# Swin window attention with another order of work on the engines and four score buffers

**Trace summary.** The page is one execution under the profiler, slowest core; times in us unless marked ns, Lnnn a source line. Parts: engine busy times, 40 slices in busy tenths (PEclk is TensorE's granted clock), DMA queues, the critical chain, the costliest instruction groups (busy, mean ns, idle before and its releaser), DMA issues.

```text
span 876.9 us, 18822 instructions; the slowest of 8 cores (868.1 to 876.9 us)
## 1 busy us (share of the span) xinstructions
PE 759.3 (87%) x7331; PEld 429.6 (49%) x7331; DVE 505.6 (58%) x867; ACT 561.3 (64%) x1044; POOL 335.3 (38%) x338
## 2 busy tenths in 40 slices
PE   6979888669798885898989899989989997899994
PEld 3536555423465553354844574476348433533442
DVE  4457878524677884357573674558265746363431
ACT  1367776557577673766777677766767776366662
POOL 2067778300777882021520060034005100255663
PEclk9989999969899998899999999999999998799997
DMA  3150000000001001001000000000000000355882
GB/s 80 19 173 14 17 23 21 21 9 1 1 15 25 17 23 24 1 1 50 1 1 1 1 1 1 1 1 1 2 0 2 1 1 0 81 129 112 158 157 44
DMA packets 34556, 26.98 MB, mean 31 GB/s; under 512 B 23381, under 2 KB 32213, under 8 KB 34310
## 3 DMA queue, kind: packets, MB, share of 16 engines
q1 hardware_dynamic: 34078, 25.70, 13.6%
q10 hardware_dynamic: 392, 0.09, 0.1%
HBM read 23.01 MB, written 2.21 MB: 29 GB/s over the span
## 4 chain that ended last, share of the span: by engine, by line
PE 58%; DVE 14%; ACT 8%; issue 6%; POOL 6%; SPq 3%; DMA 3%; POOLq 0%; ACTq 0%; DVEq 0%
PE bank L228 8%; PE bank L389 8%; PE bank L380 7%; PE bank L1638 4%; PE bank L1647 3%; PE bank L1212 3%; POOL ssb L923 3%; DVE ssb L869 3%; DVE osb L901 3%; PE bank L1126 2%; PE bank L1223 2%; PE bank L1201 2%; PE bank L761 2%; PE bank L1343 2%; DVE smax L875 2%
## 5 line engine op out<-in xcount | busy, mean ns | idle before, releaser
L923 POOL TENSOR_TENSOR ssb<-ssb,smax 128x784 f32<-128x784 f32 x64 | 97.3, 1520 | 50.6 <-DVE smax L875 50.5
L247 ACT ACTIVATE rs<-bank,rows 128x396 f32<-128x396 f32 (+1 forms) x128 | 74.6, 589 | 55.1 <-PE bank L228 51.1
L228 PE MATMUL bank<-KS,spread 128*128 128x396 f32 (+1 forms) x240 | 102.6, 554 | 8.1 <-ACT KS L241 2.8
L1303 POOL TENSOR_TENSOR qs<-raw,qm 99x512 f32<-99x512 f32 x16 | 17.2, 1075 | 205.0 <-DVE qm L1273 205.0
L1705 ACT ACTIVATE hid<-bank,mv 128x396 f32<-128x396 f32 x128 | 65.2, 592 | 34.2 <-PE bank L1638 34.2
L806 ACT ACTIVATE ssb<-ssb 128x784 f32<-128x784 f32 x64 | 56.0, 876 | 43.3 <-POOL ssb L923 42.8
L380 PE MATMUL bank<-XN,w1p 64*128 64x396 f32 (+1 forms) x384 | 75.8, 520 | 5.8 <-ACT hid L409 3.5
L1726 DVE SCALAR_TENSOR_TENSOR pos<-bank,mv,KS 128x396 f32<-128x396 f32 x64 | 40.0, 629 | 68.5 <-PE bank L1647 55.3
L409 ACT ACTIVATE hid<-bank,lv 128x396 f32<-128x396 f32 x128 | 63.3, 610 | 21.8 <-PE bank L380 21.7
L228 PEld LDWEIGHTS bank<-KS,spread 128*128 128x128 f32 x240 | 45.4, 207 | 60.3 <-issue 20.3
L1740 POOL TENSOR_TENSOR pos<-pos 128x396 f32<-128x396 f32 x56 | 57.4, 1025 | 37.7 <-DVE pos L1726 32.8
(11 more groups left out here) (214 smaller groups left out, 1532.1 us busy)
## 6 DMA issues: line engine op xcount, KB each, us to landing
KS<-moe_weights SPq DMA_DIRECT2D x128, 99.0 KB, 4.4
rspread<-swin_reciprocals SPq DMA_DIRECT2D x128, 24.5 KB
lw<-in_lin_w SPq DMA_DIRECT2D x4, 512.0 KB, 8.4
pos<-in_positions SPq DMA_DIRECT2D x1, 1584.0 KB, 9.6
out<-raw SPq DMA_DIRECT2D x14, 99.0 KB
tw<-in_tok_w SPq DMA_DIRECT2D x2, 512.0 KB, 4.4
totals<-oraw SPq DMA_DIRECT2D x64, 6.1 KB
rel<-in_rpb_rev SPq DMA_DIRECT2D x49, 3.1 KB, 2.4
```

What stands on the lines that cost most here:

```text
L228: pe.matmul(banks[var_banks[k % NV]][:, 0:width], spread[:, :], square_of(k), start=True, stop=True).then_inc(s_var, 1)
L247: act.activation(rs[:, (it * CH + k) % RS, 0:width], banks[var_banks[k % NV]][:, 0:width], ACT.Abs_reciprocal_sqrt, bias=eps).then_inc(s_r ...
L923: pool.tensor_tensor(sv, sv, smax[:, i % 3, :].unsqueeze(2).broadcast_to([P, 2 * HEADS, WIN]), ALU.subtract).then_inc(sa["sub"], 1)
```

**Old kernel.**

| | before |
|---|---|
| time, median of 3 | 879.61 us |
| the profiled execution's own time | 879.35 us |
| its span (slowest core) | 876.9 us |
| cores, shortest and longest span | 868.1 and 876.9 us |
| TensorE busy | 759.3 us (87%) |
| VectorE busy | 505.6 us (58%) |
| ScalarE busy | 561.3 us (64%) |
| GpSimd busy | 335.3 us (38%) |
| maximum subtraction L923, all 64 units | 97.3 us, 1520 ns each |
| exponential L806 | 56.0 us, 876 ns each |
| row maximum L875 | 62.1 us, 970 ns each |

**Reference program.**

```python
WS = 7; C = 64; NH = 8; HD = 8; N = 49          # 8 x 8 windows of 49 tokens per image
qkv = (xw @ qkv_w.T + qkv_b)                    # xw: layer norm, cut into windows
attn = einsum('bhnd,bhmd->bhnm', q * SCALE, k) + rpb[rpi]   # + mask in the shifted block
attn = softmax(attn, axis=-1)
o = einsum('bhnm,bhmd->bhnd', attn, v).reshape(B_, N, C)
x = shortcut + window_reverse(o @ proj_w.T + proj_b)
```

**Patch.** The loop gets one more slot: transposes, eviction and value product of a unit come one slot later (the transposes 3 slots after the scores, the value product 4), and the reciprocal, the multiplication and the projection of a strip one slot later too. The score and maximum tiles get 4 buffers in place of 3, the transposed probabilities and the values 3 in place of 2. Inside a slot TensorE now has scores, projections of queries, values or keys, transposes, value product, output projection; before, the value product stood ahead of the transposes and the values, and queries and keys behind them. Keys are made before queries, and keys, values and queries of the next strip stand in slots 0, 1 and 3, and 2 of four. On ScalarE the exponential moves from the front of the slot to its end. On VectorE the reciprocal stands ahead of the copy of the slot. The bank-0 waits follow the new order. The three squares that ScalarE makes for the next layer norm are in slots UNITS + 2, + 3 and + 5.

```diff
-            ssb = sbt("ssb", [P, 3, 2 * HEADS, C])
-            smax = sbt("smax", [P, 3, 2 * HEADS])
-            probT = sbt("probT", [P, 2, 2 * TPU])
-            vb = sbt("vb", [P, 2, 4, 2, HEADS // 2, QUAD])
+            ssb = sbt("ssb", [P, 4, 2 * HEADS, C])
+            smax = sbt("smax", [P, 4, 2 * HEADS])
+            probT = sbt("probT", [P, 3, 2 * TPU])
+            vb = sbt("vb", [P, 3, 4, 2, HEADS // 2, QUAD])
...
-                SLOTS = UNITS + 8
+                SLOTS = UNITS + 9
                 score_banks = psum[:, 1:5, 0:TWOQ * WIN]
                 prob_banks = psum[:, 5:7, :].rearrange("p h (x n) -> p h x n", n=C)[:, :, :, 0:WIN]
 
+                LN2_ACT_AT = {UNITS + 2: 4, UNITS + 3: 5, UNITS + 5: 6}
+
+                def keys_at(i):
+                    return i // UPS + 1 if i % UPS == 0 and i // UPS + 1 < NW else None
+
+                def values_at(i):
+                    return i // 2 if i % 2 == 1 and 0 <= i < UNITS else None
+
                 def queries_at(i):
-                    return i // UPS + 1 if i % UPS == 0 and i // UPS + 1 < NW else None
-
-                def keys_at(i):
-                    return i // UPS + 1 if i % UPS == 1 and i // UPS + 1 < NW else None
-
-                def values_at(i):
-                    return i // 2 if i % 2 == 0 and 0 <= i < UNITS else None
+                    return i // UPS + 1 if i % UPS == 2 and i // UPS + 1 < NW else None
 
                 def projection_at(i):
-                    s, r = divmod(i - 11, UPS)
+                    s, r = divmod(i - 12, UPS)
                     return s if r == 0 and 0 <= s < NW else None
 
                 def values_bank_free(pe, i):
 
-                    if i % UPS == 0 and i >= 12:
-                        pe.wait_ge(sa["pev"], at("pev", NW, (i - 12) // UPS))
-                    elif i % UPS == 2 and i // UPS + 1 < NW:
+                    if i % UPS == 1 and i >= 13:
+                        pe.wait_ge(sa["pev"], at("pev", NW, (i - 13) // UPS))
+                    elif i % UPS == 1:
                         pe.wait_ge(sa["kev"], at("kev", NW, i // UPS + 1))
-                    elif i:
+                    elif i // UPS + 1 < NW:
+                        pe.wait_ge(sa["qev"], at("qev", NW, i // UPS + 1))
+                    else:
+                        pe.wait_ge(sa["vev"], at("vev", UNITS // 2, i // 2 - 1))
+
+                def projection_bank_free(pe, i):
+
+                    if i // UPS + 1 < NW:
+                        pe.wait_ge(sa["kev"], at("kev", NW, i // UPS + 1))
+                    elif i <= UNITS:
                         pe.wait_ge(sa["vev"], at("vev", UNITS // 2, i // 2 - 1))
                     else:
-                        pe.wait_ge(sa["kev"], at("kev", NW, 0))
+                        pe.wait_ge(sa["pev"], at("pev", NW, (i - 16) // UPS))
 
                 @block.tensor
                 def _(pe):
...
+                        s = queries_at(i)
+                        if s is not None:
+                            if s == 0:
+                                pe.wait_ge(sa["kev"], at("kev", NW, 0))
+                            else:
+                                pe.wait_ge(sa["vev"], at("vev", UNITS // 2, i // 2 - 1))
+                            pe.matmul(banks[0][:, 0:STRIP], tw[:, it, TW["q"]:TW["q"] + P],
+                                      XN[:, s * STRIP:(s + 1) * STRIP], start=True, stop=True).then_inc(sa["q"], 1)
+                        m = values_at(i)
+                        if m is not None:
+                            values_bank_free(pe, i)
+                            for n in range(4):
+                                a = (4 * m + n) * WIN
+                                for e in range(2):
+                                    last = pe.matmul(banks[0][e * C:(e + 1) * C, n * C:(n + 1) * C], XN[:, a:a + C],
+                                                     tw[:, it, TW["v"] + e * C:TW["v"] + (e + 1) * C],
+                                                     start=True, stop=True)
+                            last.then_inc(sa["v"], 1)
+                        s = keys_at(i)
+                        if s is not None:
+                            if s == 0:
+                                pe.wait_ge(s_xn, norms * CH + 1)
+                            elif s == 1:
+                                pe.wait_ge(sa["qev"], at("qev", NW, 0))
+                            else:
+                                pe.wait_ge(sa["vev"], at("vev", UNITS // 2, i // 2 - 1))
+                            pe.matmul(banks[0][:, 0:STRIP], tw[:, it, TW["k"]:TW["k"] + P],
+                                      XN[:, s * STRIP:(s + 1) * STRIP], start=True, stop=True).then_inc(sa["k"], 1)
                         u = i - 3
+                        if 0 <= u < UNITS:
+                            pe.wait_ge(sa["exp"], at("exp", UNITS, u))
+                            if u >= 1:
+                                pe.wait_ge(sa["tev"], at("tev", UNITS, u - 1))
+                            for h in range(2):
+                                for j in range(HEADS // 2):
+                                    last = pe.transpose(banks[5 + h][:, j * P:(j + 1) * P],
+                                                        ssb[:, u % 4, 2 * (4 * h + j):2 * (4 * h + j) + 2, :],
+                                                        ident[:, :])
+                            last.then_inc(sa["t"], 1)
+                        u = i - 4
                         if 0 <= u < UNITS:
                             pe.wait_ge(sa["tev"], at("tev", UNITS, u))
                             pe.wait_ge(sa["vev"], at("vev", UNITS // 2, u // 2))
@@ -738,58 +788,21 @@
                                         a = (h * 4 + j) * 2 * WIN + w * WIN
                                         o = (h * 2 + w) * WIN
                                         last = pe.matmul(banks[7][j * QUAD:(j + 1) * QUAD, o:o + WIN],
-                                                         vb[:, u // 2 % 2, u % 2 * 2 + w, h, j, :],
-                                                         probT[:, u % 2, a:a + WIN], start=True, stop=True)
+                                                         vb[:, u // 2 % 3, u % 2 * 2 + w, h, j, :],
+                                                         probT[:, u % 3, a:a + WIN], start=True, stop=True)
                             last.then_inc(sa["av"], 1)
-                        m = values_at(i)
-                        if m is not None:
...
                         s = projection_at(i)
                         if s is not None:
                             pe.wait_ge(sa["nrm"], at("nrm", NW, s))
-                            if i - 1 < UNITS:
-                                pe.wait_ge(sa["vev"], at("vev", UNITS // 2, (i - 1) // 2))
-                            else:
-                                pe.wait_ge(sa["pev"], at("pev", NW, s - 1))
+                            projection_bank_free(pe, i)
                             for h in range(2):
                                 last = pe.matmul(banks[0][h * C:(h + 1) * C, 0:STRIP], tw[:, it, TW["p"]:TW["p"] + C],
                                                  osb[:, h, :], start=True, stop=True)
                             last.then_inc(sa["pj"], 1)
-                        if i in (UNITS + 2, UNITS + 3):
+                        if i in (UNITS + 3, UNITS + 4):
...
                     for i in range(-UPS, SLOTS):
-                        u = i - 1
-                        if 0 <= u < UNITS:
-                            act.wait_ge(sa["sub"], at("sub", UNITS, u))
-                            sv = ssb[:, u % 3, :, 0:WIN]
-                            act.activation(sv, sv, ACT.Exp).then_inc(sa["exp"], 1)
-                        if i == UNITS + 1:
-                            act.activation(junk[:, :], junk[:, :], ACT.Abs_reciprocal_sqrt)
+                        s = keys_at(i)
+                        if s is not None:
+                            act.wait_ge(sa["k"], at("k", NW, s))
+                            if s >= 2:
+                                act.wait_ge(sa["kbd"], at("kbd", UNITS, UPS * (s - 1) - 1))
+                            act.activation(ksb[:, s % 2, :], banks[0][:, 0:STRIP], ACT.Identity,
+                                           bias=tv[:, it, TV["k"]:TV["k"] + 1]).then_inc(sa["kev"], 1)
                         m = values_at(i)
                         if m is not None:
                             act.wait_ge(sa["v"], at("v", UNITS // 2, m))
-                            if m >= 2:
-                                act.wait_ge(sa["av"], at("av", UNITS, 2 * m - 3))
+                            if m >= 3:
+                                act.wait_ge(sa["av"], at("av", UNITS, 2 * m - 5))
                             for e in range(2):
                                 r = slice(e * C, (e + 1) * C)
-                                o = vb[r, m % 2, :, :, :, e * HD:(e + 1) * HD]
```

(75 more changed lines are left out.)

**After the run.** Faster: a run takes 2.8% less time than it did.

The change is faster by more than was forecast. The two undisturbed runs took 854.45 and 854.61 us, against a median of 879.92 us before. The ratio is given as 0.972 (95% interval 0.9704 to 0.9737), which is 24.6 us less; the medians differ by 25.4 us.

A forecast was written before the change was run, and what follows sets the result against it. The prediction took in-order engines waiting in turn as the bound, with TensorE's 11.85 us as floor. Per block, 8 us plus 1 less 4 gave 5, cut to 4; both blocks 8 us, hence 871.6 us, range 865 to 878.5.

The forecast's parts named there:

- The period is set by engines that wait in turn for each other, and no engine is full: Main loop: a 13.73 us period comes from in-order engines waiting in turn; the busiest, TensorE, works 11.85 us of it.
- One more slot, and one more buffer for each, let the waits overlap: Main loop: an extra slot and buffers between stages overlap waits, saving 1.4 us in each of about 5.5 periods.
- The floor is TensorE's 11.85 us; I expect 12.3: Main loop: the period falls from 13.73 us towards TensorE's busy time of 11.85 us, but only to 12.3 us.
- VectorE's two long pieces: Main loop: multiplication and the wait for the reciprocal's totals still stall TensorE now and then, hence 12.3, not 11.85 us.
- 1 us more in the first slots: Start of a block: the first slots save an estimated 1 us more, besides the loop's 8 us a block.
- The last reciprocal but one comes 4 us later: End of a block: this reciprocal comes about 6.2 us after the last addition instead of 2.15, a loss of 4 us.
- What follows is unchanged: End of a block: everything after the reciprocal of the last strip but one takes as long as before.
- The cut: Whole block: the gain of about 5 us is lowered to 4 us for order waits that can't be seen.
- The way to the other side: Loop and end: period stays 13.7 us, later gather loses 4 us a block, giving 888 us; slower overall had chance 0.09.

**Why the prediction was right in direction and too small.**

**The cause of the 24.6 us.** TensorE is the engine with the most work in this loop (35.56 us in 41.2), and before the change it stood still three times in each period of four slots: 0.83 us for ScalarE's eviction of the transposes, 0.6 us for its eviction of the values out of bank 0, and 0.45 us for VectorE's copy, 1.88 us together. The changed orders took nearly all of these waits away, so that it is busy 34.98 of 35.50 us and a period takes 11.9 us, not 13.73. The changed orders also shortened the start of a block by 4.0 and 4.5 us. No single part did it all. One was tried alone, the bank-0 schedule, by which keys, values and queries stand in slots of their own: put into the kernel of before it took 864.63 us (ratio 0.9835), 14.5 us of the gain. Taken out of the changed kernel, each part cost 11 to 21 us: without the extra slot it took 868.23 us, with the exponential back at the front of ScalarE's slot 865.55 us, with the old bank-0 schedule 868.87 us, and with the value product back ahead of the transposes on TensorE 875.71 us, against 854.5 us with all. The new place of the value product alone on the kernel of before was not tried, nor the new place of the reciprocal by itself. ScalarE's eviction of the transposes (0.83 us) and its evictions of bank 0 are short; what cost time was how soon behind the matmul their user stood. The Trainium skill, "PSUM — Partial Sum Buffer", section "Engine vs sequencer instructions", says that the queues of ScalarE, VectorE and GpSimd are strictly first in, first out, and that matmuls start and complete in program order; the traces agree: with the value product first, TensorE waited 0.41 us for an eviction before it took up the values and transposes behind.

**"The period is set by engines that wait in turn for each other, and no engine is full": right.** The waits that the traces name are these, and they went.

**"One more slot, and one more buffer for each, let the waits overlap": this step failed.** I credited the extra slot and the buffers with the gain, and gave the order inside the slots nothing, except as the danger that bank 0 might keep the period where it was. With the extra slot, the buffers and TensorE's new place of the value product, but the old bank-0 schedule and the exponential at the front, the kernel took 906.52 us, slower than before. The bank-0 schedule alone, with no extra slot and no buffer, gave 14.5 us. The extra slot pays only when the orders are right too.

**"The floor is TensorE's 11.85 us; I expect 12.3": the period came out near the floor, and the size of the rest was wrong.** The measured period is 11.9 us. It lies so near 11.85 partly by chance: TensorE's own busy time fell a little too, to 11.66 us a period (mean of 8 cores), and 0.2 us of waits are left. I left 0.45 us a period for VectorE's two long pieces. They stayed (VectorE waits up to 2.0 us for the totals), but hardly any of it reached TensorE: it waited for VectorE on some cores only, 0.3 to 0.7 us at a time. The 21 slots after the first ten gave 10.6 us a block, not 8.

**"1 us more in the first slots": 4.0 and 4.5 us.** This is the term that was furthest off. The first two slots of before hold values, queries and keys in bank 0, each behind the eviction of the one ahead. In one core's timeline VectorE's second addition of the bias, which needs the second scores, comes 4.47 us after the first before, and 2.48 us after. The first slots have no stages of earlier units to fill such waits. The bank-0 schedule alone gave 2.95 us of the 4.0 in the first block and 2.7 us of the 4.5 in the second; what gave the rest was not taken apart.

**"The last reciprocal but one comes 4 us later": right.** Counted from VectorE's last addition of the bias it came at 6.3 us, not 2.15, so 4.1 and 4.2 us later. With the extra slot undone it was back at 2.28 us. The copy that feeds its gather stands in the slot of the last addition.

**"What follows is unchanged": wrong, because the path was another.** From there to the last multiplication took 2.6 us less in the first block and 1.1 us less in the second. I had the end of a block go through the reciprocal of the last strip but one. It goes through the last gather of totals, which needs both the last copy and a free DMA queue. Before, on nearly every core the copy came last: the queue was free at 8.5 and 7.3 us after the last addition (first and second block, mean of 8 cores), the copy was made at 9.3 and 8.8 us, and the gather started at 9.4 and 8.8 us. After, the queue came last: copy at 10.7 and 10.8 us, queue free at 11.4 and 11.9 us, gather at 11.5 and 11.9 us. So the gather moved by 2.0 and 3.1 us and not by 4, since the later reciprocal was partly paid for by a queue that had waited for the copy anyway. From the start of the gather to the last multiplication it took 11.3 and 10.7 us before, 10.8 and 10.7 us after. The end thus lost 1.5 and 3.1 us a block, where I had 4.

**The sum.** I had 8 + 1 - 4 = 5 us a block, cut to 4 for waits that I could not see. Measured: 10.6 + 4.3 - 4.2 + 1.8 = 12.5 us (means of both blocks). The cut had no row behind it, and no wait of its kind showed up. Over both blocks that is 25 us where I had 8.

**The way to the other side.** I priced a period left at 13.7 us by bank 0 and the reciprocal, with a later gather, at 888 us. It didn't come, but something like it exists. The extra slot with the old bank-0 schedule and the exponential at the front took 906.52 us, ratio 1.0306. Its period is 14.5 us where the granted clock is 1.00, and longer (15.75 us in one period) where it fell to 0.89. ScalarE then waits for GpSimd with an eviction behind it, and TensorE waits 2.0 us for this eviction. For the buffers as such, only this is known: with the bank-0 schedule and ScalarE's order but without the extra slot they add nothing (period 12.8 us, against 12.7 with the schedule alone). The buffers alone on the kernel of before were not tried.

**What to carry to other kernels.**

In a software pipeline over in-order engines, list for each engine what stands between the making of a thing and its use, and compare that with the latency of the stage in between. The eviction of the transposes needs 0.83 us, and one position of a matmul block in TensorE's order decided 1.26 us of a period of 12. Put an operation that may wait (here the exponential, which waits for GpSimd) behind the evictions that the bottleneck engine needs, and give a bank that several stages share one user per slot. When one engine is nearly full in the loop and the change takes its waits away by order, price the period near that engine's own busy time (11.85 us here before, and 11.9 us measured), price the fill separately, and look at the drain, the end of the loop, for the slot that the extra depth moves to the end.

**What the runs showed of the hardware.**

VectorE's multiplication L901 (128x784, two inputs in SBUF) took 2.24 us in nearly every strip of the loop of before and 0.97 us at its end, where GpSimd was idle. The timelines show one waiting for the other to end, not both slowed. Kernel before, VectorE and then GpSimd (start, duration):

```profile
116.56 2.24 DVE L901 TENSOR_TENSOR osb<-oraw,rspread 128x784 f32<-128x784 f32 x1
```

```profile
116.46 1.52 POOL L923 TENSOR_TENSOR ssb<-ssb,smax 128x784 f32<-128x784 f32 x1 [0.36 <-DVE smax L875]
117.93 1.57 POOL L917 TENSOR_TENSOR kbd<-ksb,headmask 128x392 f32<-128x392 f32 x1
```

GpSimd's subtraction began first and kept its 1.52 us. The multiplication ended 0.82 us after it, and the next GpSimd operation, 0.84 us elsewhere, took 1.57 us and ended 0.70 us after the multiplication. After the change the order is sometimes the other way, and the other engine pays. VectorE, then GpSimd, core 5:

```profile
112.82 1.10 DVE L916 TENSOR_TENSOR osb<-oraw,rspread 128x784 f32<-128x784 f32 x1
```

```profile
113.04 2.26 POOL L938 TENSOR_TENSOR ssb<-ssb,smax 128x784 f32<-128x784 f32 x1
```

The subtraction that comes second ends 1.38 us after the multiplication. The Trainium skill, "SBUF — State Buffer", section "Who interferes with whom", states that a VectorE operation with two SBUF inputs and a GpSimd operation that reads SBUF share a port as an exclusive lock, held by whichever issues first; these traces agree. It took little from this case: the mean multiplication in the loop is 2.2 us before and 1.8 us after, on an engine that is not the fullest one.
